# A graph network in one kernel: attention in pairs of heads and thirds of the targets, three places for edge records, messages in two pieces

## The diff under test

The attention runs in 6 phases (2 pairs of heads by 3 windows of up to 1042 targets) instead of 5 windows of 4 heads, with 3 banks for a head and window. The first counts of the maxima, and of the attention, are loaded ahead of the stage that uses them. The bias is added to the input rows at the beginning, these are written out and read again in two portions near the end of the attention. The records of the outgoing weights lie elsewhere and are loaded before the layer norm; the table of layer 1 is stored in 5 pieces; GpSimd clears the aggregates. The records of the edge turns have three places instead of two, and the messages of a turn are multiplied in two instructions instead of four. The core of the diff:

```diff
+THIRD = (N + 2) // 3
+X_EARLY = 16
...
+        ctd = view(o_b, LANES, 2 * N).rearrange("p (r s d) -> p r s d", r=2, s=NT)
+        assert T1 * C_REC <= 2 * N <= 2 * NT * EVEN
+        o_heads = (o_b + 2 * NT * EVEN, o_cb, o_cb + NT * EVEN, o_b + 3 * NT * EVEN)
+        as_b = [view(o_, LANES, NT * EVEN) for o_ in o_heads]
+        by_block = [heads_.rearrange("p (i k) -> p i k", k=EVEN) for heads_ in as_b]
...
+        ab = [view(o_, LANES, 4 * THIRD).rearrange("p (a d) -> p a d", a=4) for o_ in (o_x, o_c)]
+        assert o_c + 4 * THIRD <= o_x and X_EARLY * D <= 4 * THIRD
...
-        pay_s = view(o_pay, LANES, 2 * F_T * S_REC).rearrange("p (s j c) -> p s j c", s=2, j=F_T)
+        pay_s = [view(o_, LANES, F_T * S_REC).rearrange("p (j c) -> p j c", j=F_T)
+                 for o_ in (o_pay, o_pay + F_T * S_REC, o_x + 3 * PAIRS * LANES)]
...
+        pay_w = view(o_free, LANES, T1 * C_REC).rearrange("p (t c) -> p t c", c=C_REC)
+        o_w1 = o_free + T1 * C_REC
+        wohs = view(o_w1, LANES, 2 * CT_G * LANES).rearrange("p (r j k) -> p r j k", r=2, j=CT_G)
...
+        thirds = [(THIRD * n, min(THIRD, N - THIRD * n)) for n in range(3)]
         halves_d = [(0, WIDE), (WIDE, N - WIDE)]
+        pairs_ = [(range(h0, h0 + 2), win) for h0 in (0, 2) for win in thirds]
+        single = [(range(1), win) for win in halves_d]
         GAT = [
-            dict(H=HEADS, F=FH, h=h1, ab=ab, e1=e1, ct=ct, outT=outT, NCT=3, RE=6, AT_ONCE=2, WIN=narrow, BANKS=2),
-            dict(H=1, F=G3, h=h3, ab=ab3, e1=e13, ct=ct3, outT=outT3, NCT=4, RE=5, AT_ONCE=1, WIN=halves_d, BANKS=4),
-            dict(H=1, F=G3, h=h3, ab=ab3, e1=e13, ct=ct3, outT=outT3, NCT=4, RE=5, AT_ONCE=1, WIN=halves_d, BANKS=4),
+            dict(H=HEADS, F=FH, h=h1, ab=ab, e1=e1, ct=ct, outT=outT, NCT=3, RE=6, HP=2, PHASES=pairs_, BANKS=3),
...
+                sp.dma_start(by_node(t_x0)[a:b], xs0[a:b]).then_inc(s["x_out"], 16)
...
+            sp.wait_ge(s["cb_oh"], 3 * W_STEPS)
+            whole = (NT - 1) * NT // PAIRS
+            for r in range(3):
+                sp.wait_ge(st_c[r], 32 * len(range(r, whole, 3)))
+            for i in range(2):
+                sp.dma_start(ctd[:, i, 0:NT - 1, :], v_ct[:, 0:NT - 1, P * i:P * (i + 1)]).then_inc(ctl[i], 16)
             sp.wait_ge(s["cb_mm"], 1 + T1)
-            for h in range(HEADS - 1):
-                sp.dma_start(by_block[:, h, :, 0:P], scores_of(h)).then_inc(as_head[h], 16)
+            sp.dma_start(by_block[0][:, :, 0:P], scores_of(0)).then_inc(as_head[0], 16)
+            for r in range(3):
+                sp.wait_ge(st_c[r], 32 * len(range(r, GROUPS, 3)))
+            for i in range(2):
+                sp.dma_start(ctd[:, i, NT - 1, :], v_ct[:, NT - 1, P * i:P * (i + 1)]).then_inc(ctl[i], 16)
+            for h in range(1, HEADS - 1):
+                sp.dma_start(by_block[h][:, :, 0:P], scores_of(h)).then_inc(as_head[h], 16)
...
-                if wn >= 2:
-                    sp.wait_ge(s["g_pre"], g_steps[n] + (wn - 1) * NT * g["H"])
-                d0, width = g["WIN"][wn]
-                v = d_ab[0:2 * g["H"] * NT, :].rearrange("(a i) p -> a (i p)", i=NT)[:, d0:d0 + width]
-                sp.dma_start(g["ab"][wn % 2][:, :, 0:width], v.partition_broadcast(LANES)).then_inc(ab_in[wn % 2], 16)
+                if ph >= 2:
+                    sp.wait_ge(s["g_pre"], g_steps[n] + (ph - 1) * NT * g["HP"])
+                heads, (d0, width) = g["PHASES"][ph]
+                v = d_ab[0:2 * g["H"] * NT, :].rearrange("(k h i) p -> k h (i p)", k=2, i=NT)
+                for k in range(2):
+                    sp.dma_start(g["ab"][ph % 2][:, len(heads) * k:len(heads) * (k + 1), 0:width],
+                                 v[k, heads[0]:heads[-1] + 1, d0:d0 + width].partition_broadcast(LANES))\
+                        .then_inc(ab_in[ph % 2], 16)
...
+                            sp.dma_start(xs[a:b_, 0:X_EARLY], by_node(t_x0)[a:b_, 0:X_EARLY]).then_inc(s["in_x"], 16)
+
+            sp.wait_ge(s["x_neg"], NT)
+            for q in range(GAT[0]["NCT"]):
+                counts_in(0, q)
             for i in (NT - 2, NT - 1):
                 sp.wait_ge(st_c[3 + i % 2], masks_out(i))
             sp.wait_ge(s["x_max"], 2 * HEADS * NT)
             terms_out(0, 2 * HEADS * NT)
-            attention_loads(0, 0)
+            attention_loads(0, GAT[0]["NCT"])
+            sp.wait_ge(s["g_mm"], STEPS[0])
+            for a, b in lanes_of(P):
+                sp.dma_start(xs[a:b, X_EARLY:NT], by_node(t_x0)[a:b, X_EARLY:NT]).then_inc(s["x_rest"], 16)
 
             for sl in range(SLOTS):
                 sp.wait_ge(ringed[sl], ring_done(sl))
 
-            all_tiles(sp, "a1")
-            for a, b in lanes_of(P):
-                sp.dma_start(by_node(t_x1)[a:b], r1[a:b]).then_inc(s["table_ready"], 16)
-
-            def edge_load(f):
-                if f >= 2:
-                    sp.wait_ge(s["e_onehot"], f - 1)
-                    sp.wait_ge(s["e_msg"], F_G * (f - 1))
-                sp.dma_start(pay_s[:, f % 2, :, :], vs[:, F_T * f:F_T * (f + 1), :]).then_inc(pay_in[f % 2], 16)
-
-            edge_load(0)
-            edge_load(1)
-
-            wait_once(sp, "taken", "x1")
-            for a, b in lanes_of(P):
-                sp.dma_start(by_node(t_rows)[a:b], xs[a:b]).then_inc(s["rows_out"], 16)
-            sp.wait_ge(s["table_ready"], 32)
             for n in range(12):
                 cut = slice(n * (T1 // 12), (n + 1) * (T1 // 12))
                 sp.dma_start(pay_w[:, cut, :], vc[:, cut, :]).then_inc(s["cb_pay"], 16)
             sp.dma_start(tables_w, d_tab).then_inc(s["tab_in"], 16)
             sp.dma_start(ends_w, d_last).then_inc(s["tab_in"], 16)
+
+            def edge_load(f):
+                if f >= 3:
+                    sp.wait_ge(s["e_onehot"], f - 2)
+                    sp.wait_ge(s["e_msg"], F_G * (f - 2))
+                sp.dma_start(pay_s[f % 3], vs[:, F_T * f:F_T * (f + 1), :]).then_inc(pay_in[f % 3], 16)
+
+            sp.wait_ge(s["g_fin"], NT)
+            edge_load(0)
+            edge_load(1)
+            for k in range(NNI):
+                rows = slice(NSL * k, NSL * (k + 1))
+                sp.wait_ge(nsem("a1"), nbase("a1") + NSL * (k + 1))
+                for a, b in lanes_of(P):
+                    sp.dma_start(by_node(t_x1)[a:b, rows], r1[a:b, rows]).then_inc(s["table_ready"], 16)
+
+            wait_once(sp, "taken", "x1")
+            for a, b in lanes_of(P):
+                sp.dma_start(by_node(t_rows)[a:b], xs[a:b]).then_inc(s["rows_out"], 16)
+            for to, frm in W_LATE:
+                sp.dma_start(to, frm).then_inc(s["w_next"], 16)
+            sp.wait_ge(s["rows_out"], 32)
             for f in range(2, F_STEPS):
                 edge_load(f)
...
+            pool.wait_ge(s["g_mm"], STEPS[0])
+            settle(G.memset(r0, 0.0))
+            pool.wait_ge(s["table_ready"], 32 * NNI)
             for f in range(F_STEPS):
-                pool.wait_ge(pay_in[f % 2], 16 * (f // 2 + 1))
+                pool.wait_ge(pay_in[f % 3], 16 * (f // 3 + 1))
...
+            def with_bias(it, sl):
+                nwait(dve, "a0", it, sl)
+                row = flat(xs0[:, bass.ds(tile_no(it, sl), 1), :])
+                V.tensor_tensor(row, row, bias0[:, :], ALU.add)
+            tiles(dve, (turn_copy("c0", "t0", "m0"), 0), (with_bias, 1))
...
+                    ph, b, k, h_, (_, width) = step_of(g, q)
+                    if q % (NT * HP) == 0:
+                        earlier = sum(len(range(ph % 2, len(x_["PHASES"]), 2)) for x_ in GAT[:n])
+                        dve.wait_ge(ab_in[ph % 2], 32 * (earlier + ph // 2 + 1))
                     if q >= g["RE"]:
                         dve.wait_ge(s["g_mm"], g_steps[n] + q - g["RE"] + 1)
-                    width = g["WIN"][wn][1]
-                    terms = g["ab"][wn % 2]
-                    V.scalar_tensor_tensor(g["e1"][:, q % g["RE"], 0:width], terms[:, H + h_, 0:width], as2[:, b, h_:h_ + 1],
-                                           terms[:, h_, 0:width], ALU.add, ALU.max).then_inc(s["g_pre"], 1)
+                    terms = g["ab"][ph % 2]
+                    V.scalar_tensor_tensor(g["e1"][:, q % g["RE"], 0:width], terms[:, HP + k, 0:width], as2[:, b, h_:h_ + 1],
+                                           terms[:, k, 0:width], ALU.add, ALU.max).then_inc(s["g_pre"], 1)
 
                 def counted(q):
 
-                    width = g["WIN"][q // (NT * H)][1]
-                    a = g["e1"][:, q % g["RE"]:q % g["RE"] + g["AT_ONCE"], 0:width]
-                    wait_counts(dve, f"gat{n}", q // g["H"])
-                    dve.wait_ge(s["g_exp"], g_steps[n] + q + g["AT_ONCE"])
-                    times = g["ct"][:, q // g["H"] % g["NCT"], 0:width].unsqueeze(1).to_broadcast([LANES, g["AT_ONCE"], width])
-                    V.scalar_tensor_tensor(a, a, 2.0, times, ALU.min, ALU.mult).then_inc(s["g_mul"], g["AT_ONCE"])
+                    width = step_of(g, q)[4][1]
```

(144 more changed lines are left out.)

48 lines of the change are left out of this document (19 added, 29 removed).

## The program it belongs to

```python
# layer 0: attention, 4 heads of 64
h = jnp.einsum('nd,hdf->nhf', x, W)
e = jax.nn.leaky_relu(a_src[src] + a_dst[dst], NEG_SLOPE)
emax = jax.lax.stop_gradient(jax.ops.segment_max(e, dst, num_segments=N))
ex = jnp.exp(e - emax[dst])
denom = jax.ops.segment_sum(ex, dst, num_segments=N)
alpha = ex / denom[dst]
msg = h[src] * alpha[:, :, None]
out = jax.ops.segment_sum(msg, dst, num_segments=N)
return out.reshape(N, H * Fh) + bias
...
# layer 1: messages through a filter of each edge
filt = jax.nn.silu(rbf @ Wf1 + bf1) @ Wf2 + bf2
msg = x[col] * filt
agg = jax.ops.segment_sum(msg, row, num_segments=x.shape[0])
...
# layer 2: sums weighed by edge, in both directions
a_in = jax.ops.segment_sum(feat_in[src] * iw[:, None], dst, num_segments=N)
a_out = jax.ops.segment_sum(feat_out[dst] * ow[:, None], src, num_segments=N)
```

## Baseline

| | before |
|---|---|
| median of 3 runs | 6179.09 us (6177.42 to 6180.1) |
| profiled execution, its span | 6174.94 us, 6173.0 us |
| attention of layer 0 (from 2464 to 3204 us): span; VectorE busy | 740.00 us; 737.39 us |
| between it and the edge turns (3204 to 3303 us) | 41.00 and 58.00 us |
| edge turns (3303 to 4540 us): span; VectorE, GpSimd, TensorE busy | 1237.00 us; 1073.57, 846.29, 933.28 us |
| mean granted TensorE clock, attention and edge turns | 0.99 and 0.84 |
| data moved, attention and edge turns | 105 and 213 GB/s |

### One profiled run, no edit

How to read it: one execution, slowest core, us unless ns; L and a number is a source line. 1 busy time by engine, 2 the same in 40 slices (tenths; PEclk the granted TensorE clock), 3 DMA queues, 4 the chain that set the end, 5 groups by cost and what they waited for, 6 DMA issues and landing times.

```text
span 6173.0 us, 82807 instructions
## 1 busy us (share of the span) xinstructions
PE 4795.3 (78%) x22989; PEld 3323.6 (54%) x22989; DVE 4562.9 (74%) x5821; ACT 2174.2 (35%) x3980; POOL 2884.4 (47%) x3116
## 2 busy tenths in 40 slices
PE   5869999989999333877774777777788999955548
PEld 3438888878888332333334666666674555441213
DVE  8986775459999698999996888888864000169796
ACT  4654443435553233555542222222224000133233
POOL 2677777777777777860004777777710000000000
PEclk9759999999999655999986888888888999958777
DMA  8918954469998999542316666666641444037573
GB/s 221 252 27 232 287 177 136 139 213 303 311 307 263 319 330 304 174 133 73 75 36 210 221 226 219 222 225 226 216 84 44 151 153 151 13 102 229 174 228 124
DMA packets 696176, 1161.96 MB, mean 188 GB/s; under 512 B 268249, under 2 KB 483780, under 8 KB 681893
## 3 DMA queue, kind: packets, MB, share of 16 engines
q1 hardware_dynamic: 329563, 539.70, 30.3%
q0 software_dynamic: 134656, 328.87, 17.3%
q10 hardware_dynamic: 231626, 289.16, 13.9%
HBM read 672.47 MB, written 484.93 MB: 187 GB/s over the span
## 4 chain that ended last, share of the span: by engine, by line
PE 43%; DVE 32%; issue 11%; DMA 7%; POOL 5%; ACT 1%; SPq 1%; DVEq 0%; ACTq 0%; POOLq 0%
PE psall L1562 12%; PE psall L1595 10%; PE psall L1747 9%; DVE arena L2321 7%; DVE arena L2331 7%; DVE arena L2292 6%; POOL arena L1014 5%; DMA arena<-table_x,arena 4%; PE psall L1680 3%; DVE arena L2553 3%; PE psall L1551 1%; PE psall L1518 1%; DVE arena L1982 1%; DMA arena<-slots_by_src 1%; DVE arena L2387 1%
## 5 line engine op out<-in xcount | busy, mean ns | idle before, releaser
L1014 POOL DMA_INDIRECT arena<-table_x,arena x856 | 861.6, 1007 | 908.3 <-DMA arena<-slots_by_src 648.0
L1657 PE MATMUL psall<-arena 128*65 128x313 f32 (+1 forms) x2800 | 867.5, 453 | 263.2 <-DVE arena L2331 263.2
L1003 POOL DMA_INDIRECT slots_by_src<-arena,pos_s x806 | 912.7, 1132 | 255.5 <-issue 235.8
L981 POOL DMA_INDIRECT slots_by_block_pair<-arena x806 | 841.0, 1043 | 378.8 <-issue 216.6
L1680 PE MATMUL psall<-arena 128*125 128x256 f32 x1712 | 563.9, 500 | 293.0 <-DVE arena L2387 292.7
L1179 ACT ACTIVATE arena<-psall 128x500 f32<-128x500 f32 (+3 forms) x668 | 306.1, 465 | 1342.2 <-PE psall L1692 1014.9
L1657 PEld LDWEIGHTS psall<-arena 128*65 128x65 f32 (+1 forms) x2800 | 337.6, 130 | 792.1 <-DVE arena L2331 405.3
L1562 PE MATMUL psall<-shared_w,arena 128*128 128x256 f32 x3264 | 752.1, 384 | 2.0 <-DVE arena L2224 2.0
L1595 PE MATMUL psall<-arena 128*128 128x250 f32 x2880 | 629.0, 378 | 42.5 <-issue 22.3
L1562 PEld LDWEIGHTS psall<-shared_w,arena 128*128 128x128 f32 x3264 | 607.6, 191 | 76.2 <-DVE arena L2224 2.1
L1680 PEld LDWEIGHTS psall<-arena 128*125 128x125 f32 x1712 | 416.0, 254 | 417.6 <-DVE arena L2387 334.0
(11 more groups left out here) (337 smaller groups left out, 7138.4 us busy)
## 6 DMA issues: line engine op xcount, KB each, us to landing
arena<-slots_by_src SPq DMA_DIRECT2D x107, 1040.0 KB
filters<-arena ACTq DMA_DIRECT2D x204, 520.0 KB
arena<-filters POOLq DMA_DIRECT2D x202, 520.0 KB
slots_by_src<-shared_on SPq DMA_DIRECT2D x15, 4680.0 KB
weights_out<-arena ACTq DMA_DIRECT2D x125, 320.0 KB, 3.7
arena<-counts SPq DMA_DIRECT2D x50, 781.5 KB, 4.3
counts<-arena ACTq DMA_DIRECT2D x125, 312.5 KB
weights_in<-arena ACTq DMA_DIRECT2D x125, 312.5 KB
```

The costliest lines, as they stand in the source:

```text
L981: G.indirect_dma_start(slots_c, bass.IndirectOffsetOnAxis(ap=pos_c[:, j, q:q + 1], axis=0), rec_c[:, c, :], None).then_inc(s["scattered_c" ...
L1003: G.indirect_dma_start(slots_s, bass.IndirectOffsetOnAxis(ap=pos_s[:, c:c + 1], axis=0), ring_s[:, g % SLOTS, c % TG, :], None).then_inc(r ...
L1014: G.indirect_dma_start(hg[:, f % 2, j, :], None, t_x1, bass.IndirectOffsetOnAxis(ap=pay_s[:, f % 2, j, S_IDX:S_IDX + 1].bitcast(I32), axis ...
L1657: last = MM(ps[gat_bank(n, wn, h_, c)][0:F + 1, 0:z - a], rows, g["e1"][:, q % g["RE"], a:z], start=(b == 0), stop=(b == NT - 1))
```

## Forecast, written ahead of the run

GpSimd's gathers were taken to pace the edge turns and VectorE the attention. Gains of 120 + 40 + 20 + 34 = 214 us gave 5965; with 10 allowed for slower gathers, 5975 us, range 5915 to 6050.

## Measured

Change in run time: -0.82%.

The change took the kernel from 6178.26 to 6127.02 us (medians of 4 runs each); the ratio is 0.9918, 95% interval 0.9901 to 0.9935. It is faster, by 51 us, and outside the range that was given.

The account below looks back on a forecast made before the run.

Parts of the forecast that it names:

- The edge turns: Edge stage paced by GpSimd's gathers: a third place for records removes 116.2 us of waiting; counted as 120 us gained.
- The step that failed: Edge turns: longer messages spare VectorE starts but count for nothing, as VectorE isn't the limit; GpSimd's remaining 1102 us stays.
- The attention: Attention, VectorE busy 737 of 740 us: 450 instructions instead of 750 save 80 us, half taken for overlap, 40 us.
- The maxima: Ahead of the maxima: of 44.31 us some 20 go with the early loads.
- Before the edge turns: Between attention and edge turns: steps no longer wait for late records, 42 us less some 8 for the last store, 34.
- The beginning: Start of the kernel: the bias's addition, 6.74 us, moves here from later and is charged the same.
- The way to the other side: Attention waits for doubled counts, 93 MB at 105 GB/s, 150 us more; with slower gathers 6275 us; slower overall given 0.04.

## Review

### Why the prediction was wrong

The forecast was 5975 us, with a range of 5915 to 6050; 6127 us were measured. The direction held, the size didn't: 51 us of 203 were gained.

**The main cause.** The edge turns were to give 120 us and gave none (1209.4 us before, 1226.3 after). The third place did what was expected of it: the wait of 116.2 us for records vanished. What ate most of it up is that the messages became longer, and with them the gathers, on average from 1007 to 1108 ns. With four messages put back alone and all else kept, the kernel took 6045.7 us (ratio to before 0.9803 against 0.9918 with the change), the gathers 1004 ns and the edge turns 1145.3 us. With the long messages kept but one operand taken from PSUM, so that the filters are left out, the gathers took 953 ns, the edge turns 1103.8 us and the kernel 5997.5 (ratio 0.9737). So it isn't the length as such, nor the transfers, and in the trace of the change only the messages, the one VectorE instruction of the turns with both inputs in SBUF, have long gathers beginning in them (185 of the 186 over 1.05 us; the other began in an addition of that kind just ahead): a VectorE instruction with both inputs in SBUF holds up a gather of GpSimd that begins while it runs, until it ends. The Trainium skill states such a conflict in SBUF — State Buffer, Who interferes with whom and Summary: rules for kernel authors: an instruction of VectorE with two SBUF inputs contends with one of GpSimd that reads SBUF, and the second to start waits for the first. The trace agrees for a gather that starts second: it reads its indices from SBUF, and the long ones end 0.81 to 0.83 us after a message's end. The other way round it shows no wait: the 93 messages that began while a gather ran took 1.22 us like the rest.

**The step that failed** is the sentence that the longer messages spare VectorE starts and "count for nothing", and with it that GpSimd's time in the edge turns but for that wait, 846.3 us busy, 228.4 of starts and 27.4 of waits for sums, stays as it is. Instead of these 1102 us the stage had 930.8 + 261.2 + 26.1 = 1218, as much more as the wait had been: 84.5 us of longer gathers, and 32.8 us of starts that had lain inside the wait. VectorE indeed wasn't the limit; GpSimd was, and the change made VectorE lengthen GpSimd's own instructions. The trace of before showed it already: most gathers took 0.95 us, but 146 of 856 took 1.06 to 1.48, and each of these began inside a message (start, length):

```profile
3908.60 0.69 DVE L2387 TENSOR_TENSOR arena<-arena 128x512 f32<-128x512 f32 x1
3908.87 1.24 POOL L1014 DMA_INDIRECT arena<-table_x,arena  x1 [0.30 <-PE psall L1680]
3910.42 0.95 POOL L1014 DMA_INDIRECT arena<-table_x,arena  x1 [0.30 <-issue]
```

Why fewer messages with less total length (2 x 1.22 against 4 x 0.69 us a turn) hold up more is in the intervals. A held gather ends 0.82 us after the message, and the next gather starts 0.30 later, 1.12 after it. The second long message starts 0.87 after the first ended, so that this next gather falls into it too. In one such turn of the change the two gathers took 1.53 and 1.80 us and so lost 0.58 and 0.85; in a turn with four short messages two were held as well, but for 0.47 and 0.29. Over the whole stage of the change 82 of 107 first messages held a gather, by 0.59 us on average, and 103 of the 107 second ones, by 0.80. Together the long gathers lost 133 us against 46 before, taken as the time over 0.95 us.

**The two parts don't add.** Both were put back singly and together, all else kept as changed. Edge turns by profile, in us:

| | four messages | two messages |
|---|---|---|
| two places | 1210.2 | 1243.3 |
| three places | 1145.3 | 1226.3 |

The third place is worth 65 us with short messages and 17 with long ones. These are single profiled executions; the times of the whole kernels, each against the kernel before, give 61 and some 34, so the 17 is the less certain. Even the 65 are fewer than the 116.2 counted as 120. With short messages and two places the wait for records was 114.6 us. Some 33 of it are plain: the 0.30 us at the start of each turn's first gather lay inside the wait and came back as issue time (223.4 to 256.0 us). Another 16.4 stood ahead of the third turn's first gather alone, and there 10.9 of waiting for TensorE's sums took their place with three places. At the end 8 more were lost: the last message ended 16.9 us after the last gather instead of 8.6, for a reason that wasn't followed.

**The attention** was to give 40 us, by fewer and longer VectorE instructions, and gave 34 (735.5 to 701.3). VectorE didn't wait for the doubled counts. The mechanism was right, and the size nearly; that half of the starts would be lost to overlap was a guess that came out well.

**The maxima.** 20 us were to go ahead of them with the early loads; from the end of the counts to the first scores 440.2 us became 424.4, so 16 went. VectorE's idle time before the first maximum fell by 18, from 44.3 to 26.1; what is left there goes through the scores' load (24.79 us in the chain).

**Before the edge turns** 34 us were to go, as the edge stage would no longer wait for its late records, and the 6.74 of the bias's addition; from the last multiplication to the first message 111.0 us became 86.6, so 24 went. The step "can start when the table is stored" was incomplete: the steps that build the weights on ScalarE and TensorE still waited for the store of the new rows (16.54 us in the chain), since their results go where the rows lay.

**The beginning** was charged 6.74 us for the bias's addition, which moved there; the end of the counts came 10.3 later. TensorE, busy for all 60.00 us from 500 to 560 before, was busy for 47.87 of them after, and the chain there goes through the loads of the edge attributes, queued on SyncE behind the new store of the rows; no run left that store out. The window after:

```profile
500.00:560.00 60.00, 47.87 (x225) 38.85 (x224) 30.70 (x51) 17.50 (x43) 48.07 (x51) 0.89 1.02 265
```

(Columns: window, its length, busy time of TensorE, its weight loads, VectorE, ScalarE and GpSimd, clock, share of the transfer engines, GB/s.)

**The way to the other side** that was named, the attention waiting for its doubled counts at 105 GB/s, didn't come about. Its 93 MB were too few, since 167 GB/s over 701 us are 117, but the 105 GB/s were no bound: the stage moved 167, and no multiplication waited.

### What to carry to other kernels

Where GpSimd issues the indirect transfers that pace a stage, as here, a VectorE instruction with both inputs in SBUF is part of that pace, even if VectorE itself has time to spare; look at whether GpSimd's instructions have two durations, and what runs beside the long ones. Joining such VectorE instructions saves starts on an engine that waits anyway and lengthens the hold on the one that doesn't; here an operand in PSUM took the hold away (gathers at 953 ns). And a wait that is removed is worth its length less what was hidden in it.

### What the runs showed of the hardware

The hold can go on far beyond one instruction. In one execution an indirect scatter of GpSimd that began with an attention instruction of VectorE (2579.67 us) ended 574.82 us later, 0.88 us after the attention's last one; in that time VectorE ran 369 instructions with both inputs in SBUF, each begun before the one ahead of it had ended, and the next scatters took 0.97 us. In the six other profiled executions of before, after and the variants no scatter of that stage took over 4.37 us; why this one got no turn for so long was not tried.

Not every instruction of GpSimd is held: in that stage, just ahead of the long scatter, a plain load issued by GpSimd took 0.58 us and a memset 0.33, the same as after the attention's end, while the four scatters ahead of them took 3.2 to 4.4 us. That fits a conflict over reading SBUF, which only the indirect ones need for their indices; it was not tested apart.
